# A two-layer attention model on one core: two norms moved from features on the partitions to tokens on the partitions

## The chip, the core and the metric

The kernel runs on one core of a Trainium2 chip. Its time is that of one execution on the device, in microseconds (us); the time of a version is the median of several timed runs. The engines are named as in the profile: PE is TensorE (PEld its weight loads), DVE is VectorE, ACT is ScalarE, POOL is GpSimd, SP is SyncE, which here only issues DMAs. [...]

## What is computed

`x` holds 16 batches of 256 tokens with 256 features. Two layers follow each other. Both have 16 heads of 16 features; all weights are inputs. Cut to what matters:

```python
# layer 0, conditioned by t = cond (16 x 64)
def rmsnorm(x, g, b):                       # g, b: t @ W + bias, one row per batch
    return g * x * rsqrt(mean(x * x, -1) + 1e-6) + b
x1 = x + attention(rmsnorm(x, g1, b1), Wq, Wk, Wv) @ Wo.T
f  = x1 + (silu(h @ gate.T) * (h @ hid.T)) @ out.T      # h = rmsnorm(x1, g2, b2)
x2 = x + f
# layer 1, masked attention, then a norm of its OUTPUT
out = attention(x2, Wq, Wk, Wv, mask) @ Wo.T
xn  = out / sqrt(mean(out * out, -1) + 1e-6) * rms_scale
result = x2 + xn * (1 + scale) + shift                  # scale, shift from cond
```

So three norms are computed for each batch: of the input (N below), of the sum after layer 0's attention (C in layer 0), and of layer 1's projected attention output (C in layer 1, finished in R). The change touches the first and the third.

## The kernel before

**Layout.** Almost everything has features on the partitions: `X` (all 16 batches, resident), `nrm`, `y`, `crm` are 128 x 512 tiles, two chunks of 128 features side by side with 256 tokens each. fp32 precision in the projections comes from splitting operands into a high and a low part (`xnh`, `xnl`, and so on) and multiplying three products.

**Pipeline.** The program is a software pipeline over steps s = -3 to 33. In step s, stage N norms batch s+3, A projects queries and keys of s+2, V and B1 project values and compute a first set of scores for the row maxima of s+1, B2 computes scores, exponentials and `values` (probabilities times V) of s, C divides, projects with `Wo` and norms s-1, C2 and C3 are the SwiGLU of layer 0, and R finishes the output of s-2 in layer 1. Batches 0 to 15 are layer 0, 16 to 31 the same batches in layer 1. Each step is eight slots g = 0 to 7; every engine runs its own list of operations slot by slot in the written order, and semaphores join them. Steps 3 to 12 and 19 to 28 are loops of two steps; the rest is unrolled. Layer 1 takes a short path, with only one half of the keys. N stages exist only in steps -3 to 12. Steps -3 and -2 are `lone`: nothing of attention runs beside them.

**A norm, before.** POOL squares the tile (`squares` for the input, L1386, into `nrm`; L1427 for the other two, into `dg`). TensorE sums the squares over the partitions with matmuls against a column of 1/256 (`mean_squares`, L762): four matmuls per norm (two token halves, two feature chunks), each of which the profile records twice, so eight records a norm. The result has tokens on partitions, one column per half. VectorE adds epsilon (`rsqrt`), POOL raises to -0.5 (L1384), VectorE multiplies the identity by the roots (`diagonals`, L1035), TensorE spreads the diagonals over the partitions with a matmul against ones (`broadcast_rstd`, L770, banks `bcN`, `bcC`, `bcR`), VectorE multiplies the tile by that (`normalize`, L1041), and ScalarE applies gain and shift per feature (`affine`). While both N and a C stage are in a step, `mean_squares` runs both norms in slot 5, sixteen records. In layer 1 it is slot 6.

**PSUM.** The banks `work0`, `work1` (and `acc` for some of layer 1) are dealt out in a fixed rotation that is worked out from `bank_uses`; a bank is opened by TensorE, and freed by the engine that reads it. `s1ps` holds the scores for the maxima, which VectorE reduces (L969) slot by slot; `s2ps` the second set of scores, whose operand `stack` is loaded from a scratch in DRAM that the split queries and keys were written to, together with the shift rows (the row maxima, `shift_split` on POOL, then transposed, copied and sent by SP at L504). `pvps` holds the output of `values` (L675): four heads at a time, each on 32 partitions of its own, with a V tile `vaug` of 32 columns per head: 16 features, a column of ones for the softmax sums, and zeros.

**Queues.** SP issues all loads and stores in order: in each step first the waits and the load of the next `X` batch, then the writes to scratch, the loads of `stack`, the shift rows, the store of the result. Layer 1's `y` is copied out of the `Wo` bank by ScalarE (L1287); its query projection is at L567 and follows `mean_squares` at the turn of a step.

Of the kernel before, what the change touches and what calls it, by code (L numbers as in the profile page):

```python
# [44 lines left out]
P = 128  # L45
B = 16
# [17 lines left out]
VW = 32  # L64
NEG = -1.0e38
# [52 lines left out]
def bank_uses(L):  # L118

    uses = []  # L120
    for g in range(SLOTS):
        if g == 0 and ramp(L):
            uses += ["Q"] * (L["A"] == 0) + ["ms"] * lone(L) + ["K"] * (L["A"] == 0)
# [20 lines left out]
        if g == ms_slot(L):  # L144
            uses.append("ms")
# [103 lines left out]
def build(nc, xT, w0, w_ffn, w_out, w1, condT, cond_w, cond_b, rms_scale, mask, maskT, yT):  # L249
    ctx = ExitStack()  # L250
    with ctx:
# [20 lines left out]
        vaug = [sb(f"vaug{i}", [P, TC, H, VW], F32) for i in range(2)]  # L272
# [25 lines left out]
        mean1 = sb("mean1", [P, 1], F32)  # L298
        cond = sb("cond", [P, CCH, B], F32)
# [31 lines left out]
        x_loaded = sem("x_loaded")  # L331
# [23 lines left out]
        sq_n = sem("sq_n")  # L355
# [9 lines left out]
        c_affine = sem("c_affine")  # L365
# [47 lines left out]
        def _(sp):  # L413
# [12 lines left out]
            load_x(0)  # L426
# [7 lines left out]
            sp.wait_ge(x_loaded, 16)  # L434
            load_x(1)
# [4 lines left out]
            load_raw(GATE)  # L440

# [31 lines left out]
            def step(st):  # L473
# [13 lines left out]
                x_before = held(16 * n_x)  # L487
                scratch_read = held(48 * (n_a - 1))
# [73 lines left out]
        def _(pe):  # L562
# [101 lines left out]
            def values(st, pair):  # L664
# [73 lines left out]
            def output_projection(st):  # L738
# [3 lines left out]
                project_T(bank, 3, oh, ol).then_inc(full, 1)  # L742
# [6 lines left out]
            def mean_squares(st):  # L749

                bank, full = open_bank(st, "ms")
                jobs = []
                if st.L["N"] == 0:
                    after(pe, sq_n, st.n(3) + 1)
                    jobs.append((nrm[:, :, :], 0))
                if st.L["C"] is not None:
                    after(pe, sq_c, st.n(-1) + 1)
                    jobs.append((dg[:, :, :].rearrange("p (c u) t -> p c (u t)", c=FC), 2))
                for src, col in jobs:
                    for t in range(TC):  # L760
                        for c in range(FC):
                            last = mm(bank[:, col + t:col + t + 1], src[:, c, P * t:P * (t + 1)],  # L762
# [761 lines left out]
```

## Time and profile before

| | |
|---|---|
| Time, median of 3 runs | 973.15 us (971.93 to 973.56) |
| Span of the profiled execution | 977.7 us (the page gives no time around it) |
| PE busy | 925.6 us, 95% |
| PEld busy | 784.7 us, 80% |
| DVE busy | 576.3 us, 59% |
| ACT busy | 527.9 us, 54% |
| POOL busy | 428.4 us, 44% |
| DMA | 91.31 MB, mean 93 GB/s |

Busy times are shares of the span of one execution, over all stages. The rows that say where the time is set are those of single stretches: the stage table gives for a stretch of time how long each engine was busy, the chain of waits follows back from the last instruction what released what, and the timeline lists an engine's instructions with their start and length.

### The profile page before, as it was taken

How to read it: one execution, taken by the hardware profiler on the slowest of the kernel's cores; microseconds unless marked ns; L12 is line 12 of the kernel's file. 1: busy time of each engine (PE TensorE's matmuls, PEld its weight loads, DVE VectorE, ACT ScalarE, POOL GpSimd, SP SyncE). 2: the span in 40 equal slices, each digit the busy share in tenths (PEclk: the TensorE clock that was granted, in tenths of full speed). 3: DMA queues.
4: the chain of work that ended last, by engine and by line, in shares of the span. 5: the costliest groups of instructions: out<-in, count | busy, mean ns of one | idle time of the engine just before them, and what ended most of it. 6: DMA issues, size and time to landing. Idle time of an engine off the chain costs nothing.

```text
span 977.7 us, 24519 instructions
## 1 busy us (share of the span) xinstructions
PE 925.6 (95%) x8228; PEld 784.7 (80%) x8228; DVE 576.3 (59%) x1141; ACT 527.9 (54%) x1110; POOL 428.4 (44%) x641
## 2 busy tenths in 40 slices
PE   8788999999999999999999999999998999999984
PEld 6355698898988889889888898898897777777752
DVE  3755556556565565655655666555546666667641
ACT  2346546545465465555654654554555666565652
POOL 2765344433444343434443343443443545454522
PEclk9788899999999999999999999999999999999997
DMA  4754423322233223322332134124234666666611
GB/s 132 181 136 109 93 67 69 84 67 45 65 75 76 65 59 71 86 45 65 75 76 65 45 79 108 34 67 107 53 83 124 156 164 163 169 160 168 167 47 36
DMA packets 89423, 91.31 MB, mean 93 GB/s; under 512 B 7984, under 2 KB 70224, under 8 KB 89360
## 3 DMA queue, kind: packets, MB, share of 16 engines
q1 hardware_dynamic: 89360, 90.50, 38.0%
q8 instruction: 36, 0.59, 0.3%
q14 instruction: 27, 0.22, 0.1%
HBM read 60.30 MB, written 29.36 MB: 92 GB/s over the span
## 4 chain that ended last, share of the span: by engine, by line
PE 84%; DVE 4%; POOL 4%; ACT 3%; issue 3%; DMA 1%; SPq 0%; POOLq 0%; DVEq 0%; ACTq 0%
PE work L567 14%; PE work L568 12%; PE work L569 12%; PE pvps L675 9%; PE s2ps L659 7%; PE s1ps L636 6%; PE work L762 4%; PE work L708 3%; PE acc L567 3%; PE acc L568 3%; PE acc L569 3%; PE s1ps L621 2%; PE work L770 2%; PE work L722 1%; DVE nmax L969 1%
## 5 line engine op out<-in xcount | busy, mean ns | idle before, releaser
L1161 ACT ACTIVATE E<-s2ps 128x512 f32<-128x512 f32 x384 | 215.1, 599 | 197.0 <-PE s2ps L659 128.9
L969 DVE TENSOR_REDUCE nmax<-s1ps 128x2 f32<-128x512 f32 x256 | 163.9, 682 | 26.4 <-PE s1ps L636 26.0
L1049 DVE SCALAR_TENSOR_TENSOR th<-th,work 128x256 f32<-128x256 f32 x128 | 54.0, 422 | 173.8 <-ACT th L1179 173.8
L567 PE MATMUL work<-xch,Gh 128*128 128x256 f32 x512 | 155.3, 303 | 0.0
L1473 POOL TENSOR_TENSOR hl<-hf,hh 128x256 fp32r<-128x256 f32 x128 | 94.8, 741 | 132.3 <-PE acc L569 78.1
L569 PE MATMUL work<-xch,Gl 128*128 128x256 f32 x512 | 147.1, 287 | 0.0
L568 PE MATMUL work<-xcl,Gh 128*128 128x256 f32 x512 | 147.1, 287 | 0.0
L659 PE MATMUL s2ps<-stack 100*128 100x256 bf16 x768 | 128.8, 276 | 2.6 <-ACT E L1161 1.4
L567 PEld LDWEIGHTS work<-xch,Gh 128*128 128x128 f32 x512 | 99.6, 195 | 8.2 <-issue 6.6
L962 DVE TENSOR_REDUCE nmax<-s1ps 128x4 f32<-128x512 f32 x128 | 85.4, 684 | 29.5 <-PE s1ps L621 29.4
L675 PE MATMUL pvps<-E,vaug 128*32 128x256 f32 x1536 | 99.0, 392 | 3.0 <-ACT E L1161 3.0
L568 PEld LDWEIGHTS work<-xcl,Gh 128*128 128x128 f32 x512 | 99.9, 195 | 0.3
L569 PEld LDWEIGHTS work<-xch,Gl 128*128 128x128 f32 x512 | 100.0, 195 | 0.0
L636 PE MATMUL s1ps<-stack 96*128 96x256 bf16 x512 | 82.8, 281 | 8.4 <-DVE nmax L969 7.8
L1179 ACT ACTIVATE th<-work 128x256 f32<-128x256 f32 x128 | 49.0, 383 | 70.1 <-PE work L569 70.1
L1356 POOL TENSOR_TENSOR kp<-rest,kp 128x512 bf16<-128x512 f32 x32 | 37.3, 1166 | 107.4 <-DVE rest L1010 48.6
L567 PE MATMUL work<-xnh,Wh 128*128 128x256 f32 x256 | 79.3, 310 | 2.9 <-DVE on L989 0.9
L1356 POOL TENSOR_TENSOR qp<-rest,qp 128x512 bf16<-128x512 f32 x32 | 37.2, 1163 | 98.4 <-ACT qp L1219 83.3
L659 PEld LDWEIGHTS s2ps<-stack 100*128 100x128 bf16 x768 | 67.6, 99 | 15.4 <-ACT E L1161 3.6
L675 PEld LDWEIGHTS pvps<-E,vaug 128*32 128x32 f32 x1536 | 44.1, 112 | 39.5 <-issue 9.7
L568 PE MATMUL work<-xnl,Wh 128*128 128x256 f32 x256 | 74.0, 289 | 0.0
L569 PE MATMUL work<-xnh,Wl 128*128 128x256 f32 x256 | 73.9, 289 | 0.0
(135 smaller groups left out, 2212.4 us busy)
## 6 DMA issues: line engine op xcount, KB each, us to landing
scr<-qp SPq DMA_DIRECT2D x64, 192.0 KB, 2.3
scr<-kp SPq DMA_DIRECT2D x64, 192.0 KB, 2.3
stack<-scr SPq DMA_DIRECT2D x64, 192.0 KB, 3.1
stack<-scr SPq DMA_DIRECT2D x96, 128.0 KB, 3.3
stack<-scr SPq DMA_DIRECT2D x32, 384.0 KB, 4.6
stack<-scr SPq DMA_DIRECT2D x32, 256.0 KB, 5.2
X<-xT SPq DMA_DIRECT2D x16, 256.0 KB, 4.6
stack<-scr SPq DMA_DIRECT2D x64, 64.0 KB, 3.2
```

Source lines behind the costliest of these rows:

```text
L567: mm(out, lh, rh, start=first, stop=False, skip_group_check=True)
L568: mm(out, lh, rl, start=False, stop=False, skip_group_check=True)
L569: return mm(out, ll, rh, start=False, stop=last, skip_group_check=True)
L636: last = mm(bank[:, T * i:T * (i + 1)], qst[par][0:PARTS, h, P * qh:P * (qh + 1)], kst[par][0:PARTS, h, :], start=st.L["B1"] == 0, stop=Tr ...
L659: last = mm(bank[:, T * i:T * (i + 1)], kst[par][0:ROWS, h, P * kh:P * (kh + 1)], qst[par][0:ROWS, h, :], start=not add_mask, stop=True, s ...
L675: last = mm(pvps[32 * i:32 * (i + 1), T * (j % 2):T * (j % 2 + 1)], v_of[:, kh, h, :], E[:, exp_slot(layer, st.full, h // 2, kh), T * (h % ...
L962: v.tensor_reduce(nmax[:, g // 4, :, 2 * (g % 4):2 * (g % 4) + 2], s1ps[g % 2][:, :].rearrange("p (q h t) -> p q h t", q=2, h=2), AX_X, AL ...
L969: v.tensor_reduce(nmax[:, g // 4, qh, 2 * (g % 4):2 * (g % 4) + 2], s1ps[u % 2][:, :].rearrange("p (h t) -> p h t", h=2), AX_X, ALU.max, n ...
L1049: v.scalar_tensor_tensor(th[:, i % 2, :], th[:, i % 2, :], 1.0, bank[:, 0:T], ALU.add, ALU.mult).then_inc(silu_ready, 1)
L1161: a.activation(E[:, exp_slot(st.L["B2"], st.full, g, kh), :], s2ps[g % 2 if short else u % 2][:, :], ACT.Exp, scale=SCORE_SCALE).then_inc( ...
L1356: p.tensor_tensor(parts[:, lo_at, :, :], rest[:, :, :], parts[:, 1, :, :], ALU.subtract).then_inc(low, 1)
L1473: p.tensor_tensor(hl[:, i % 2, :], hf[:, i % 2, :], hh[:, i % 2, :].bitcast(F32), ALU.subtract).then_inc(h_low, 1)
```

## The change

The input's norm (N) and layer 1's output norm (C in layer 1, finished in R) are computed with tokens on the partitions. The post-attention norm of layer 0 stays as it was.

- `x` is also passed in with tokens as rows (`x_rows`), and SP loads each batch so into a single tile `xt`, ahead of the load of `X`. At the start, `load_rows(0)` is first in SP's order, and `load_x(0)` comes behind the gate weights.
- The sums of squares are a fused multiply and row sum on VectorE (`mean_square_rows`): two per norm, one for each 128 tokens. `input_rows` stands in slot 2, `output_rows` in slot 5 of layer 1. POOL's `squares` go for these two norms, and so do their `mean_squares` on TensorE. In the lone steps three `busy` matmul groups stand where `mean_squares` was.
- The roots are one scalar per partition, so VectorE scales the rows (`scale_rows`), and TensorE turns the result back with four transposes (`turn_rows`) into the bank where the spread roots were. ScalarE applies gain and shift straight from that bank and frees it (`affine_rows`). VectorE's `normalize` and its diagonals go for these norms.
- In layer 1 the operands of `output_projection` change sides, so that `y` has tokens on the partitions.
- `vaug` has 17 columns per head instead of 32.

The diff, cut to its core:

```diff
@@ -141,7 +142,7 @@
             uses.append("bcR")
-        if g == ms_slot(L):
+        if g == ms_slot(L) and L["C"] == 0:
             uses.append("sh0")
@@ -269,7 +270,7 @@
-        vaug = [sb(f"vaug{i}", [P, TC, H, VW], F32) for i in range(2)]
+        vaug = [sb(f"vaug{i}", [P, TC, H, VA], F32) for i in range(2)]
@@ -296,6 +297,8 @@
+        xt = sb("xt", [P, TC, D], F32)
+        row_ms = sb("row_ms", [P, 4], F32)
@@ -415,6 +420,10 @@
+            def load_rows(n):
+                sp.dma_start(xt[:, :, :], x_rows[bass.ds(n * T, T), :].rearrange("(c p) d -> p c d", p=P))\
+                  .then_inc(xt_loaded, 16)
@@ -423,7 +432,7 @@
-            load_x(0)
+            load_rows(0)
             sp.dma_start(cT[:, 0, :], condT).then_inc(cond_in_loaded, 16)
@@ -431,13 +440,16 @@
-            sp.wait_ge(x_loaded, 16)
-            load_x(1)
             load_raw(GATE)
+            load_x(0)
+            sp.wait_ge(x_loaded, 16)
+            load_x(1)
+            sp.wait_ge(n_scaled, 1)
+            load_rows(1)
@@ -518,6 +531,9 @@
                 if L["N"] == 0 and st.s0 > FIRST + 1:
+                    after(sp, xt_loaded, x_before)
+                    after(sp, n_scaled, rows_scaled)
+                    load_rows(n_x)
                     load_x(n_x)
@@ -672,7 +688,7 @@
-                            last = mm(pvps[32 * i:32 * (i + 1), T * (j % 2):T * (j % 2 + 1)],
+                            last = mm(pvps[VW * i:VW * i + VA, T * (j % 2):T * (j % 2 + 1)],
@@ -739,7 +755,15 @@
                 b, k = st.bank("T2")
-                project_T(bank, 3, oh, ol).then_inc(full, 1)
+                if st.L["C"] == 0:
+                    project_T(bank, 3, oh, ol).then_inc(full, 1)
+                    return
+                for t in range(TC):
+                    for c in range(FC):
+                        last = mm3(bank[:, D * t:D * (t + 1)], oh[:, c, P * t:P * (t + 1)],
+                                   ol[:, c, P * t:P * (t + 1)], Wh[:, 3, c, :], Wl[:, 3, c, :],
+                                   c == 0, c == FC - 1)
+                last.then_inc(full, 1)
@@ -749,26 +773,30 @@
...
+            def turn_rows(st, use, rows_, scaled, count):
+                bank, full = open_bank(st, use)
+                after(pe, scaled, count)
+                for m in range(FC):
...
+                        last = nc.tensor.transpose(bank[:, T * m + P * t:T * m + P * (t + 1)],
+                                                   rows_[:, D * t + P * m:D * t + P * (m + 1)], ident[:, :])
@@ -814,7 +842,7 @@
                         if lone(L):
-                            mean_squares(st)
+                            busy(3)
@@ -857,13 +885,13 @@
                     if g == q_slot(L, 1):
                     if g == 1 and L["R"] is not None:
-                        broadcast_rstd(st, "bcR", 2)
+                        turn_rows(st, "bcR", flat(dg[:, :, :]), y_scaled, st.n(-2) - B + 1)
                     if g == 3 and L["V"] is not None and L["C"] != 1:
                     if g == 7 and L["N"] == 0:
-                        broadcast_rstd(st, "bcN", 0)
+                        turn_rows(st, "bcN", flat(nrm[:, :, :]), n_scaled, st.n(3) + 1)
                         if g >= 2:
@@ -1014,27 +1041,62 @@
                 n = st.n(-1)
+                after(dve, x_loaded, 16 * (n + 1))
...
+            def mean_square_rows(rows_, junk, first, done):
+                for t in range(TC):
+                    v.tensor_tensor_reduce(junk[:, D * t:D * (t + 1)], rows_[:, t, :], rows_[:, t, :], 1.0 / D, 0.0,
+                                           ALU.mult, ALU.add, row_ms[:, first + t:first + t + 1]).then_inc(done, 1)
+            def input_rows(st):
+                n = st.n(3)
+                after(dve, xt_loaded, 16 * (n + 1))
+                after(dve, n_lo, n)
+                mean_square_rows(xt, flat(nrm[:, :, :]), 0, row_ms_n)
+            def output_rows(st):
+                n = st.n(-1) - B
+                b, k = st.bank("Wo")
+                after(dve, work_free[b], k + 1)
+                b, k = st.bank("bcR") if st.L["R"] is not None else st.last().bank("bcC")
+                after(dve, work_full[b], k + 1)
+                after(dve, y_scaled, n)
+                mean_square_rows(y, flat(dg[:, :, :]), 2, row_ms_y)
+            def variances(st):
+                if st.L["N"] == 0:
+                    after(dve, row_ms_n, 2 * (st.n(3) + 1))
+                    after(dve, rstd_ready, st.n(3))
+                    v.tensor_scalar(var[:, 0:2], row_ms[:, 0:2], EPS, VAR_TOP, ALU.add, ALU.min).then_inc(var_n, 1)
...
+                if st.L["C"] == 1:
+                    after(dve, row_ms_y, 2 * (st.n(-1) - B + 1))
+                    after(dve, rstd_ready, st.n(3))
+                    v.tensor_scalar(var[:, 2:4], row_ms[:, 2:4], EPS, VAR_TOP, ALU.add, ALU.min).then_inc(var_y, 1)
+            def scale_rows(dst, rows_, first, done):
+                v.tensor_tensor(dst, rows_, rstd[:, first:first + 2][:, :, None].to_broadcast([P, TC, D]),
+                                ALU.mult).then_inc(done, 1)
+            def scale(st):
...
+                if st.L["C"] == 1:
+                    scale_rows(dg[:, :, :].rearrange("p (c u) t -> p c (u t)", c=TC), y[:, :, :], 2, y_scaled)
+                if st.L["N"] == 0:
+                    after(dve, row_ms_n, 2 * (st.n(3) + 1))
+                    scale_rows(nrm[:, :, :], xt[:, :, :], 0, n_scaled)
@@ -1062,8 +1124,9 @@
                         if lone(L):
-                            rsqrt(st)
-                            diagonals(st)
+                            input_rows(st)
+                            variances(st)
+                            scale(st)
@@ -1077,11 +1140,12 @@
                             o_split(st)
-                        if L["R"] is not None:
-                            after(dve, out_stored, 16 * (st.n(-2) - B))
-                            normalize(st, "bcR", crm[:, :, :], y[:, :, :])
+                        if L["N"] == 0 and not lone(L):
+                            input_rows(st)
+                    if g == 5 and L["C"] == 1:
+                        output_rows(st)
-                        rsqrt(st)
+                        variances(st)
@@ -1097,11 +1161,7 @@
                     if (g == 7 and L["C"] == 1) or (g == 6 and (L["N"] == 0 or L["C"] == 0) and not lone(L)):
-                        diagonals(st)
...
+                        scale(st)
@@ -1183,6 +1243,17 @@
+            def affine_rows(st, use, buf, gain, shift, b, done, count):
+                bank, free = opened(st, use)
+                for c, made in enumerate((done, free)):
+                    a.activation(buf[:, c, :], bank[:, c * T:(c + 1) * T], ACT.Identity,
+                                 scale=cond[:, gain + c, bass.ds(b, 1)],
+                                 bias=cond[:, shift + c, bass.ds(b, 1)]).then_inc(made, 1)
+                after(act, done, count)
+                bank_, k = st.bank(use)
+                after(act, free, k + 1)
@@ -1272,16 +1343,14 @@
                     if g == 2 and L["R"] is not None:
-                        b, k = st.bank("bcR")
-                        after(act, work_free[b], k + 1)
-                        affine(st, crm, C_SCALE, C_SHIFT, n - B, c_affine, 2 * (n + 1))
+                        after(act, out_stored, 16 * (n - B))
+                        affine_rows(st, "bcR", crm, C_SCALE, C_SHIFT, n - B, r_affine, n - B + 1)
                     if g == 3 and L["V"] is not None and L["C"] == 1:
                     if g == 3 and L["C"] == 1:
-                            b, k = st.bank("bcR")
-                            after(act, work_free[b], k + 1)
+                            after(act, y_scaled, st.n(-2) - B + 1)
                         a.copy(flat(y[:, :, :]), bank[:, :]).then_inc(free, 1)
@@ -1298,9 +1367,7 @@
                     if g == 7 and L["N"] == 0:
-                        b, k = st.bank("bcN")
-                        after(act, work_free[b], k + 1)
-                        affine(st, nrm, C_G1, C_B1, n, n_affine, 2 * (n + 1))
+                        affine_rows(st, "bcN", nrm, C_G1, C_B1, n, n_affine, n + 1)
                         a.copy(xnh[1 - st.par][:, :, :], nrm[:, :, :]).then_inc(n_hi, 1)
@@ -1379,15 +1446,18 @@
-                b, k = st.bank("ms")
-                after(pool, work_free[b], k + 1)
+                if st.L["N"] == 0:
+                    after(pool, var_n, st.n(3) + 1)
+                    after(pool, n_scaled, st.n(3))
...
+                if st.L["C"] == 1:
+                    after(pool, var_y, st.n(-1) - B + 1)
+                    after(pool, diag_ready, B)
+                    after(pool, y_scaled, st.n(-1) - B)
@@ -1411,19 +1480,16 @@
                     if g == q_slot(L):
-                    if g == 2 and L["N"] == 0 and not lone(L):
-                        squares(st)
                     if g == q_slot(L, 1):
                     if g == 4 and L["B1"] is not None and L["C"] == 1:
-                    if L["C"] is not None and g == (3 if L["C"] == 0 else 4):
+                    if L["C"] == 0 and g == 3:
-                        b, k = st.bank("bcR") if L["R"] is not None else \
-                            st.last().bank("bcN" if st.last().L["N"] == 0 else "bcC")
-                        after(pool, work_full[b], k + 1)
+                        if st.last().L["C"] == 0:
+                            b, k = st.last().bank("bcC")
+                            after(pool, work_full[b], k + 1)
                                         y[:, :, :], y[:, :, :], ALU.mult).then_inc(sq_c, 1)
                     if g == 4 and L["B1"] is not None and L["C"] != 1:
@@ -1438,7 +1504,9 @@
                     if g == 5 and L["R"] is not None:
-                        after(pool, c_affine, 2 * (n + 1))
+                        after(pool, r_affine, n - B + 1)
+                        b, k = st.bank("bcR")
+                        after(pool, work_free[b], k + 1)
                         p.tensor_tensor(crm[:, :, :], crm[:, :, :], xb(n - B), ALU.add).then_inc(out_ready, 1)
                     if g == ms_slot(L):
...
```

## Rows read from the trace of the kernel before

**Rows 1.** Stage table: stretch; length, busy us (count) per engine; clock, DMA share, GB/s.

```profile
110.00:570.00 460.00, 457.98 (x4097) 408.93 (x4096) 276.77 (x545) 254.26 (x557) 190.39 (x275) 0.98 0.29 68
570.00:720.00 150.00, 148.47 (x1384) 132.63 (x1382) 85.55 (x178) 78.47 (x176) 64.10 (x99) 1.00 0.32 77
770.00:920.00 150.00, 143.09 (x1428) 115.17 (x1426) 102.23 (x206) 94.47 (x185) 75.59 (x127) 1.00 0.66 165
```

**Rows 2.** Chain of waits: start us, length us, engine, tile, line, count.

```profile
178.36 1.68 PE work L762 x16
...
219.00 1.68 PE work L762 x16
...
300.23 1.68 PE work L762 x16
...
339.33 1.68 PE work L762 x16
...
614.88 0.79 PE work L762 x8
```

**Rows 3.** Stage table, low-clock stretches: first and last of five.

```profile
181.10:184.40 3.30, 3.30 (x18) 3.30 (x17) 0.81 (x2) 2.14 (x6) 1.50 (x2) 0.51 0.02 7
...
539.40:542.70 3.30, 3.30 (x18) 3.21 (x16) 1.10 (x3) 2.12 (x6) 1.48 (x2) 0.50 0.01 4
```

**Rows 4.** Chain of waits in layer 0, 308 to 318 us.

```profile
308.30 0.43 PE work L770 x2
...
312.19 1.86 PE pvps L675 x32
...
317.20 0.44 PE work L708 x4
```

**Rows 5.** VectorE groups by shape: line, operation | busy us, mean ns | idle.

```profile
L1035 DVE TENSOR_TENSOR dg<-ident,rstd 128x512 f32<-128x512 f32 x12 | 8.2, 680 | 0.0
...
L943 DVE SCALAR_TENSOR_TENSOR y<-y 128x256 f32<-128x256 f32 x1 | 0.4, 414 | 0.0
```

**Rows 6.** Timeline of VectorE in layer 0: start us, length us, operation.

```profile
325.12 1.28 DVE L969 TENSOR_REDUCE nmax<-s1ps 128x2 f32<-128x512 f32 x2
...
328.84 1.28 DVE L969 TENSOR_REDUCE nmax<-s1ps 128x2 f32<-128x512 f32 x2
```

**Rows 7.** Chain of waits in layer 1, 765 to 815 us.

```profile
765.94 2.82 DMA stack<-rows
...
798.11 0.12 PE work L567
...
812.34 1.02 PE work L762 x8
...
814.27 0.12 PE work L567
```

**Rows 8.** Timelines of SP's queue and TensorE, layer 1, 813 to 817 us.

```profile
813.53 0.73 SPq L504 DMA_DIRECT2D stack<-rows  x1
...
816.87 0.39 PE L659 MATMUL s2ps<-stack 100*128 100x256 bf16 x2
```

**Rows 9.** Timeline of all engines at the end, 966 to 972 us.

```profile
966.18 1.04 POOL L1427 TENSOR_TENSOR dg<-y 128x512 f32<-128x512 f32 x1 [9.70 <-ACT y L1287]
...
967.36 1.02 PE L762 MATMUL work<-mean,dg 128*128 128x1 f32 x8 [1.93 <-POOL dg L1427]
...
969.40 0.43 DVE L1035 TENSOR_TENSOR dg<-ident,rstd 128x256 f32<-128x256 f32 x1 [0.82 <-POOL rstd L1384]
...
969.98 1.19 PE L770 MATMUL acc<-dg,ones 128*128 128x256 f32 x2 [1.59 <-DVE dg L1035]
...
971.27 0.69 DVE L1041 TENSOR_TENSOR crm<-y,acc 128x512 f32<-128x512 f32 x1 [1.44 <-PE acc L770]
```

**Rows 10.** Timelines of POOL and VectorE in the ramp, at 22 us.

```profile
22.09 1.16 POOL L1356 TENSOR_TENSOR qp<-rest,qp 128x512 bf16<-128x512 f32 x1
22.15 1.38 DVE L1035 TENSOR_TENSOR dg<-ident,rstd 128x256 f32<-128x256 f32 x1 [0.82 <-POOL rstd L1384]
```

More of the change, by code:

```diff
@@ L64 @@
 VW = 32
+VA = DH + 1
 NEG = -1.0e38
@@ L487, in step @@
                 x_before = held(16 * n_x)
+                rows_scaled = held(n_x)
                 scratch_read = held(48 * (n_a - 1))
@@ L751, in mean_squares, with broadcast_rstd @@
                 bank, full = open_bank(st, "ms")
[L752 to L759, printed above, removed]
+                after(pe, sq_c, st.n(-1) + 1)
+                src = dg[:, :, :].rearrange("p (c u) t -> p c (u t)", c=FC)
+                for t in range(TC):
+                    for c in range(FC):
+                        last = mm(bank[:, 2 + t:3 + t], src[:, c, P * t:P * (t + 1)],
+                                  mean1[:, :], start=c == 0, stop=c == FC - 1, skip_group_check=True)
+                last.then_inc(full, 1)
+            def broadcast_rstd(st):
+                bank, full = open_bank(st, "bcC")
+                after(pe, diag_ready, st.n(-1) + 1)
+                mm(bank[:, 0:T], ones[:, :], dg[:, 2:4, :].rearrange("p a b -> p (a b)"),
+                   start=True, stop=True).then_inc(full, 1)
+            def turn_rows(st, use, rows_, scaled, count):
+                bank, full = open_bank(st, use)
+                after(pe, scaled, count)
+                for m in range(FC):
                     for t in range(TC):
-                        for c in range(FC):
-                            last = mm(bank[:, col + t:col + t + 1], src[:, c, P * t:P * (t + 1)],
-                                      mean1[:, :], start=c == 0, stop=c == FC - 1, skip_group_check=True)
+                        last = nc.tensor.transpose(bank[:, T * m + P * t:T * m + P * (t + 1)],
+                                                   rows_[:, D * t + P * m:D * t + P * (m + 1)], ident[:, :])
                 last.then_inc(full, 1)
-            def broadcast_rstd(st, use, col):
-                bank, full = open_bank(st, use)
-                after(pe, diag_ready, st.n(2 if use == "bcR" else 3) + 1)
-                mm(bank[:, 0:T], ones[:, :], dg[:, col:col + 2, :].rearrange("p a b -> p (a b)"),
-                   start=True, stop=True).then_inc(full, 1)
             def shift_transpose(st, half_):
@@ L825, in step @@
                             divide_out(st)
-                    if g == ms_slot(L):
+                    if g == ms_slot(L) and L["C"] == 0:
                         mean_squares(st)
@@ L1019, in attention_residual @@
                  .then_inc(free, 1)
-            def rsqrt(st):
-                lo = 0 if st.L["N"] == 0 else 2
-                hi = 4 if st.L["C"] is not None else 2
-                c = slice(lo, hi)
-                bank, free = opened(st, "ms")
-                v.tensor_scalar(var[:, c], bank[:, c], EPS, VAR_TOP, ALU.add, ALU.min).then_inc(free, 1)
-            def diagonals(st):
-                lo = 0 if st.L["N"] == 0 else 2
-                hi = 4 if st.L["C"] is not None else 2
-                c = slice(lo, hi)
-                after(dve, rstd_ready, st.n(3) + 1)
-                v.tensor_tensor(dg[:, c, :], ident[:, :][:, None, :].to_broadcast([P, hi - lo, P]),
-                                rstd[:, c][:, :, None].to_broadcast([P, hi - lo, P]), ALU.mult)\
-                 .then_inc(diag_ready, 1)
+            def mean_square_rows(rows_, junk, first, done):
+                for t in range(TC):
+                    v.tensor_tensor_reduce(junk[:, D * t:D * (t + 1)], rows_[:, t, :], rows_[:, t, :], 1.0 / D, 0.0,
+                                           ALU.mult, ALU.add, row_ms[:, first + t:first + t + 1]).then_inc(done, 1)
@@ new lines, in variances @@
+            def variances(st):
[3 more added lines that the diff above has]
+                    v.tensor_scalar(var[:, 0:2], row_ms[:, 0:2], EPS, VAR_TOP, ALU.add, ALU.min).then_inc(var_n, 1)
+                if st.L["C"] == 0:
+                    bank, free = opened(st, "ms")
+                    after(dve, rstd_ready, st.n(3))
+                    v.tensor_scalar(var[:, 2:4], bank[:, 2:4], EPS, VAR_TOP, ALU.add, ALU.min).then_inc(free, 1)
+                if st.L["C"] == 1:
+                    after(dve, row_ms_y, 2 * (st.n(-1) - B + 1))
+                    after(dve, rstd_ready, st.n(3))
+                    v.tensor_scalar(var[:, 2:4], row_ms[:, 2:4], EPS, VAR_TOP, ALU.add, ALU.min).then_inc(var_y, 1)
```

38 lines of the change are left out of this document (19 added, 19 removed).

## The prediction

> **What bounds the kernel.** I first read the stage table [rows 1]. In it the reader sees two regimes. From 110 to 570 us, layer 0 in its steady state, TensorE is busy for 457.98 of 460 us and VectorE for only 276.77. In layer 1, from 770 to 920 us, TensorE is still the fullest engine (143.09 of 150), but it does stand still at times, and the DMA engines move more than twice as many bytes. So in layer 0 a matmul that goes away shortens the step by its own length. In layer 1 it does so only until something else arrives last.
>
> Second, the chain of waits. It runs through TensorE nearly everywhere, and at regular distances it holds a run of `mean_squares` matmuls [rows 2]: sixteen records (1.68 us) while both norms are summed, eight (0.79 us) once no input is left to norm. Their starts also give the length of a step: 39.10 us (300.23 to 339.33), or 40.64 us (178.36 to 219.00). The longer steps are those with a stretch at half clock [rows 3]: five such stretches lie between 181 and 543 us, granted 0.50 to 0.51 (1.2 GHz instead of 2.4), and the rows in front of the first are the sixteen one-column matmuls that begin at 178.36.
>
> **Own time and median.** The page gives the span, 977.7 us, and nothing around it. The median of the timed runs is 973.15, so this execution is 4.55 us above it. I make the sum against the span, and carry the difference in microseconds over to the median.
>
> **Part 1, the input's norm in layer 0.** Removed from TensorE: eight of the sixteen records, 1.68 - 0.79 = 0.89 us a step [rows 2]. The two records that spread the inverse root over the partitions (0.43 us) become four transposes; four transposes take 0.44 us [rows 4], so that exchange is worth nothing. Batches 4 to 15 are normed in steps 1 to 12, where TensorE is saturated: 12 x 0.89 = 10.7 us.
>
> VectorE gets more. Out go one 512-element normalization and half of a diagonal; in come two row sums of 256 elements and one 512-element scaling. A 512-element product of two SBUF operands takes 0.680 us, and a 256-element operation with two fp32 SBUF operands 0.414 us [rows 5]. The fused sum itself doesn't occur in the trace. Its lower bound is those 0.414 us, its upper bound the 0.680 us of twice the elements; I take the lower, the row with the same element count and the same two operands. The Trainium skill (Vector Engine (DVE) Microarchitecture Reference, section 7, Points that are easy to get wrong) says that an operation of this family with two non-bf16 SBUF sources runs at half throughput. By that rule a pair would be an estimated 1.36 us instead of 0.83, but the 0.414 us row, of just such an operation, doesn't bear it out.
>
> The sums stand in slot 2, ahead of that slot's maxima. Those ran from 325.12 to 326.40, and the next slot's maxima start at 328.84 [rows 6]. TensorE may refill the score bank only behind them, so 2.4 us lie between, which covers a pair at either bound (0.83 or 1.36). So I cost this at nothing. Were the cover gone, each step would pay what exceeds it. The row load (256 KB more a step, queued on SP ahead of the load of `X`, behind a wait on a scaling of the step before) has until slot 2 to land, some 12.9 us after the step's first `values` group (312.19 to 325.12) [rows 4, 6]: nothing either. SP is not held up, as that scaling is in slot 6 and SP enters the next step at its end. The bank of the transposes is now freed by ScalarE instead of VectorE; it is reopened by the slot-0 matmuls of the next step, behind a `values` group (1.86 us) [rows 4] and two score groups, so nothing.
>
> **Part 2, the clock.** A slow step costs 40.64 - 39.10 = 1.54 us [rows 2], and there are five [rows 3]: 7.7 us. With eight records instead of sixteen, as in the steps from 570 to 720 us and in all of layer 1, the granted clock is 1.00 throughout [rows 1]. So I count all 7.7 us as gained; the other end is zero.
>
> **Part 3, layer 1's output norm.** TensorE loses the eight records of `mean_squares`, 1.02 us there, out of a step of 16.16 us (798.11 to 814.27) [rows 7]. The square that POOL makes for them goes too, and the query projection that follows can start sooner. The operands of `output_projection` change sides, with twelve matmuls of the same shape before and after: nothing. But another chain lies close behind. The shift rows of the next batch are issued by SP at 813.53, and the first score matmuls that need them start at 816.87 [rows 8]. Where that transfer ended a wait, it took 2.82 us [rows 7]; so it lands near 816.35, 0.52 us before it is wanted. Its place in time follows the key projection and the scratch round trip, not the removed matmuls. So the gain of a step lies between 0.52 and 1.02 us; I take 0.8, as TensorE has an idle moment behind those matmuls in which a late start is partly absorbed. Fifteen steps of this layer run in sequence: 15 x 0.8 = 12.0 us, between 7.8 and 15.3. VectorE gets two sums in slot 5 and a scaling of 0.68 us in slot 7, and loses a diagonal and a normalization of 0.69 us. Its 102.23 of 150 us [rows 1] leave room; queued behind the scaling, which waits for POOL's root, is the split of the next queries.
>
> **Part 4, tail and ramp.** The last batch runs alone. Out go the square (1.04), the sums (1.02) and the normalization (0.69); in come two row sums (0.83), and a scaling of 0.68 for a diagonal of 0.43; the spreading (1.19) becomes transposes at the same price [rows 5, 9]. Net 2.75 - 0.83 - 0.25 = 1.7 us. The first norms, in the ramp, are as exposed, but the second batch's rows are loaded only behind the first scaling: between 0 and 1.7 us, I take 1.0.
>
> **The narrower V tile** (17 columns instead of 32). Its matmuls take 1.86 us for 32 records [rows 4]. They are bounded by the 256 columns that stream, which stay; I take nothing. Below nothing: faster loading might give a few tenths a group, at most some 3 us in all. Above: the second rival.
>
> **Sum.** 10.7 + 7.7 + 12.0 + 1.7 + 1.0 = 33.1 us. 977.7 - 33.1 = 944.6 for the span, and 973.15 - 33.1 = 940.0 for the median.
>
> **Rivals.**
> First, layer 1 gives nothing: VectorE and the scratch round trip take the place of the sums. VectorE operations with two SBUF operands can be held up beside POOL: a 256-element diagonal took 1.38 us beside POOL's 1.16 us subtraction [rows 10], 0.9 us more than the 0.43 of [rows 9]. The new sums and scalings are all of this kind. The Trainium skill (SBUF — State Buffer, section Who interferes with whom) has this as a rule: VectorE with two SBUF inputs contends with a GpSimd instruction that reads SBUF; the row agrees. Held so in slot 5, the sums push that slot's maxima, and with them slot 7's scores, by about what the sums saved. Then 10.7 + 7.7 + 1.7 + 1.0 = 21.1 are left: 952.1 us. Against it: POOL's largest operation in that stretch, the square, goes.
>
> Second, slower: the `values` matmuls. Four of them share the array, each with 32 columns of its own; 1.86 us for 32 records is 58 ns each, far under what one takes. If 17 columns no longer fit that arrangement and they run one after another, a group costs four times as much. Layer 0 has 32 full groups and layer 1 counts as 16: 48 x 1.86 x 3 = 268 us more, 1208 us. It decides from a slowdown of 1.4 on, where the 33 us are gone. Against it: they still start at the same four partitions, and 17 is less than 32.
>
> Third, the clock stays as it is: eight one-column records with the transposes may still be followed by low stretches. Then 33.1 - 7.7 = 25.4: 947.8 us. Against it: the 1.00 of 570 to 720 us [rows 1].
>
> Fourth, it does nothing measurable, because the sums were covered all along. The saturated TensorE of [rows 1] speaks against this: 973 us.
>
> **Chances and range.** Forecast 0.62, layer 1 without gain 0.15, clock unchanged 0.15, `values` slower (or another new wait of that size) 0.05, no effect 0.03. The first three are faster: 0.92. The range goes from 933 (15.3 instead of 12.0, 0.7 more in the ramp, 3 from the V tile) to 957 (the two rivals at 952.1 and 947.8 in part together). What can be told from no change here is about 0.2%, 2 us.
>
> **What would show it.** In the profile after: in layer 0, runs of eight records at steps of 38.2 us (39.10 - 0.89), all alike, and a granted clock of 1.00 in 110 to 570 us; in layer 1, no run of `mean_squares` at all, steps near 15.4 us, and waits of the score matmuls on the shift rows' transfer where there were almost none. The fused sum's row near 0.42 us. `values` groups still 1.86 us. It is wrong if steps of layer 0 shorten by less than 0.7 us, if TensorE begins to wait for VectorE's maxima, or if low-clock stretches remain in mid-kernel.

## The result, and the profile after

| | before | after |
|---|---|---|
| Time, median (four runs each) | 973.26 us (971.93 to 973.56) | 950.68 us (948.71 to 952.00) |
| Ratio | | 0.9758 [0.9728, 0.9787] |
| Span of the profiled execution | 977.7 us | 949.3 us |
| PE, PEld, DVE, ACT, POOL busy | 925.6, 784.7, 576.3, 527.9, 428.4 us | 889.9, 744.7, 597.1, 526.7, 401.7 us |

The change gained 22.6 us, where 33.1 were forecast: the direction and the range held, the size was too large by 10.5 us. The two profiles are 28.4 us apart, so 5.8 us of the miss lie between profile and median (experiment 1), and 4.7 in the terms of the sum.

The stage table of the kernel after, with the columns of [rows 1], which it answers:

```profile
110.00:570.00 460.00, 457.94 (x4208) 406.16 (x4200) 295.95 (x619) 263.29 (x581) 191.03 (x278) 1.00 0.32 77
570.00:720.00 150.00, 146.72 (x1360) 130.30 (x1352) 87.22 (x185) 75.86 (x169) 61.65 (x97) 1.00 0.30 72
770.00:920.00 150.00, 140.01 (x1393) 106.31 (x1392) 107.94 (x238) 96.76 (x189) 68.62 (x124) 0.98 0.63 158
```

The clock of layer 0 is 1.00 now instead of 0.98, with TensorE as full as before. In the last stretch it is 0.98 instead of 1.00: half clock shows up there now, behind 900 us.

To split the difference by stage I use one ScalarE instruction that occurs once per step, the copy into the V tile (`vaug`). I call its occurrences marks, and use the 4th, 16th, 19th, 30th and 32nd. Their start and length in us, in the timeline of the kernel before:

```profile
132.07 0.59 ACT L1198 COPY vaug<-work 128x512 f32<-128x512 f32 x1 [2.01 <-PE work L569]
...
607.67 0.59 ACT L1198 COPY vaug<-work 128x512 f32<-128x512 f32 x1 [2.01 <-PE work L569]
...
712.88 0.59 ACT L1198 COPY vaug<-work 128x512 f32<-128x512 f32 x1 [0.79 <-PE work L569]
...
906.47 0.58 ACT L1198 COPY vaug<-work 128x512 f32<-128x512 f32 x1
...
937.20 0.58 ACT L1198 COPY vaug<-work 128x512 f32<-128x512 f32 x1
```

and in that of the kernel after:

```profile
129.22 0.59 ACT L1269 COPY vaug<-work 128x512 f32<-128x512 f32 x1 [2.01 <-PE work L585]
...
587.65 0.59 ACT L1269 COPY vaug<-work 128x512 f32<-128x512 f32 x1 [2.01 <-PE work L585]
...
692.79 0.59 ACT L1269 COPY vaug<-work 128x512 f32<-128x512 f32 x1 [0.79 <-PE work L585]
...
877.53 0.59 ACT L1269 COPY vaug<-work 128x512 f32<-128x512 f32 x1
...
910.72 0.59 ACT L1269 COPY vaug<-work 128x512 f32<-128x512 f32 x1
```

The same five marks in the profiles of the experiments give the last four columns (us). The forecast's terms are dealt out by where the removed matmuls stood in the kernel before. Of the twelve steps of part 1 the first lies ahead of mark 4, so 0.9 of the 10.7 belongs to the ramp. Of the fifteen steps of part 3, eleven lie between marks 19 and 30, two between 30 and 32, and two in the tail.

| stage | before | after | gained | forecast | input only | layer 1 only | after, again | rows early, again |
|---|---|---|---|---|---|---|---|---|
| ramp, to mark 4 | 132.07 | 129.22 | 2.85 | 1.0 + 0.9 | 125.81 | 131.99 | 129.08 | 124.72 |
| layer 0, marks 4 to 16 | 475.60 | 458.43 | 17.17 | 9.8 + 7.7 | 458.33 | 475.41 | 458.26 | 458.26 |
| turn, 16 to 19 | 105.21 | 105.14 | 0.07 | 0 | 105.12 | 105.12 | 105.10 | 105.10 |
| layer 1, 19 to 30 | 193.59 | 184.74 | 8.85 | 8.8 | 192.73 | 185.58 | 185.49 | 183.05 |
| emptying, 30 to 32 | 30.73 | 33.19 | -2.46 | 1.6 | 31.65 | 31.78 | 34.18 | 29.13 |
| tail | 40.50 | 38.58 | 1.92 | 1.7 + 1.6 | 39.16 | 37.52 | 36.69 | 37.84 |

The emptying pipeline gives back 2.46 us of what layer 1 had gained. TensorE's timeline in the kernel after (the wait before an instruction stands in brackets):

```profile
898.25 1.06 PE L691 MATMUL pvps<-E,vaug 128*17 128x256 f32 x16 [0.74 <-ACT E L1221]
900.02 0.40 PE L637 MATMUL s1ps<-stack 97*128 97x128 bf16 x4 [0.71 <-DMA stack<-scr]
901.62 0.39 PE L675 MATMUL s2ps<-stack 100*128 100x256 bf16 x2 [1.21 <-DMA stack<-rows]
```

and the stage table there, two us at a time:

```profile
898.00:900.00 2.00, 1.06 (x16) 0.37 (x16) 0.97 (x3) 0.79 (x2) 1.25 (x4) 1.00 0.83 205
900.00:902.00 2.00, 0.77 (x8) 0.60 (x9) 0.69 (x1) 0.00 (x0) 0.00 (x0) 1.00 1.00 277
902.00:904.00 2.00, 2.00 (x16) 1.43 (x14) 1.01 (x4) 0.60 (x1) 0.00 (x0) 0.62 1.06 188
904.00:906.00 2.00, 1.02 (x5) 0.57 (x4) 0.95 (x2) 0.84 (x2) 0.00 (x0) 0.50 0.50 111
906.00:908.00 2.00, 2.00 (x13) 1.86 (x12) 0.00 (x0) 0.56 (x1) 0.00 (x0) 0.50 0.05 14
```

TensorE waits 1.21 us for the shift rows and is busy for 1.83 of 4 us; then the granted clock goes to 0.50. Why the rows are late stands in the chain of waits of a steady step (start, length; SPq L470 is SP's issue of the `stack` reads):

```profile
787.65 0.32 SPq L470
...
789.89 0.43 SPq L470
...
790.42 2.93 DMA stack<-rows
...
793.49 0.39 PE s2ps L675 x2
```

SP issues six reads of `stack` first, then the rows: they leave at 790.42, land 2.93 us later, and the matmul starts at 793.49. In [rows 8], by the prediction's estimate, the rows landed just before they were wanted; with TensorE's work shortened they end the wait.

Last, VectorE in slot 2, which carries the new sums. Each takes 128 x 256 elements to one value per partition (128x1), which is read out behind it (timeline after):

```profile
313.36 0.42 DVE L1052 CUSTOM_DVE_ANT_0 nrm<-xt 128x256 f32<-128x256 f32 x1
313.70 0.08 DVE L1052 DVE_READ_ACCUMULATOR2_ANT row_ms<- 128x1 f32 x1
313.70 0.95 DVE L1052 CUSTOM_DVE_ANT_0 nrm<-xt 128x256 f32<-128x256 f32 x1
314.58 0.07 DVE L1052 DVE_READ_ACCUMULATOR2_ANT row_ms<- 128x1 f32 x1
314.58 1.27 DVE L996 TENSOR_REDUCE nmax<-s1ps 128x2 f32<-128x512 f32 x2
```

and POOL beside it:

```profile
313.43 0.94 POOL L1541 TENSOR_TENSOR hl<-hf,hh 128x256 fp32r<-128x256 f32 x1
```

The first sum, which starts ahead of POOL's operation, takes 0.42 us; the second, beside POOL, 0.95. TensorE refills the score bank here:

```profile
316.38 0.61 PE L652 MATMUL s1ps<-stack 96*128 96x256 bf16 x4
```

### The profile page after: what moved, and what is told of

It is laid out like the page before. It is cut to its first block and busy times, and to the rows that moved or that the text cites. A ratio compares the mean times of both kernels' runs of the same rounds, so it can differ in the third digit from the quotient of the medians.

```text
span 949.3 us, 24392 instructions
## 1 busy us (share of the span) xinstructions
PE 889.9 (94%) x8042; PEld 744.7 (78%) x8042; DVE 597.1 (63%) x1259; ACT 526.7 (55%) x1110; POOL 401.7 (42%) x609
## 5 line engine op out<-in xcount | busy, mean ns | idle before, releaser
L583 PE MATMUL work<-xch,Gh 128*128 128x256 f32 x512 | 152.0, 297 | 0.0
L1541 POOL TENSOR_TENSOR hl<-hf,hh 128x256 fp32r<-128x256 f32 x128 | 97.1, 759 | 123.7 <-PE acc L585 74.9
L584 PE MATMUL work<-xcl,Gh 128*128 128x256 f32 x512 | 144.8, 283 | 0.0
L585 PE MATMUL work<-xch,Gl 128*128 128x256 f32 x512 | 144.6, 282 | 0.0
L583 PEld LDWEIGHTS work<-xch,Gh 128*128 128x128 f32 x512 | 97.4, 190 | 8.0 <-issue 6.8
L691 PE MATMUL pvps<-E,vaug 128*17 128x256 f32 x1536 | 96.3, 384 | 2.2 <-ACT E L1221 2.2
L584 PEld LDWEIGHTS work<-xcl,Gh 128*128 128x128 f32 x512 | 97.8, 191 | 0.0
L585 PEld LDWEIGHTS work<-xch,Gl 128*128 128x128 f32 x512 | 97.7, 191 | 0.0
L583 PE MATMUL acc<-hh,Uh 128*128 128x256 f32 x256 | 72.7, 284 | 0.0
```

The source lines that it names most:

```text
L583: mm(out, lh, rh, start=first, stop=False, skip_group_check=True)
L584: mm(out, lh, rl, start=False, stop=False, skip_group_check=True)
L585: return mm(out, ll, rh, start=False, stop=last, skip_group_check=True)
L691: last = mm(pvps[VW * i:VW * i + VA, T * (j % 2):T * (j % 2 + 1)], v_of[:, kh, h, :], E[:, exp_slot(layer, st.full, h // 2, kh), T * (h % ...
L1541: p.tensor_tensor(hl[:, i % 2, :], hf[:, i % 2, :], hh[:, i % 2, :].bitcast(F32), ALU.subtract).then_inc(h_low, 1)
```

## The experiments

**1. The kernel before, once more** (no edit).

> The kernel before once more, to see an execution of it near its median. The shown profile of before lasted 977.7 us, which is 28.4 us longer than the profile after, while the medians differ by only 22.6 us. Theory A: the five low-clock stretches between 181 and 543 us belong to that one execution, and the timed ones have few of them; then this profile has a span near 971 us and at most one such stretch in 110 to 570 us, and the clock term of the prediction (7.7 us) is not in the medians. Theory B: the stretches are in every execution; then the span is near 977 us with five stretches again, and the missing 6 us must lie in the kernel after, in layer 1 or the tail.

Measured: 974.25 us over ten runs (970.48 to 978.67), against 974.75 in the runs of the same kernel beside it. The profiled execution took 977.73 us, its span 975.5. The stage table of five stretches at the places of [rows 3]:

```profile
178.80:182.10 3.30, 3.30 (x19) 3.24 (x17) 1.14 (x2) 1.85 (x5) 1.83 (x2) 0.52 0.02 5
...
537.10:540.40 3.30, 3.30 (x19) 3.30 (x18) 1.13 (x3) 2.46 (x6) 1.52 (x2) 0.54 0.00 1
```

Theory A is not borne out: all five are there again, in the same five steps. That the median contains them is likely, but not shown, as this execution too lay 3.5 us above the median of its runs. Executions of this kernel differ by 8 us, and its first profile was a long one. With the 2.2 us that lie here between span and time, it took an estimated 979.9 us, 6.6 above the median of 973.26, and the one of the kernel after (951.32) 0.6 above its own. That difference makes up the 5.8 us between 28.4 and 22.6.

**2. The input's norm alone.** Layer 1 goes back to squares, `mean_squares`, diagonals and `normalize`, and to the old order of operands in `output_projection`; the narrow V tile stays. Cut from the edit:

```diff
-                if st.L["C"] == 1:
-                    scale_rows(dg[:, :, :].rearrange("p (c u) t -> p c (u t)", c=TC), y[:, :, :], 2, y_scaled)
...
+                        if L["R"] is not None:
+                            after(dve, out_stored, 16 * (st.n(-2) - B))
+                            normalize(st, "bcR", crm[:, :, :], y[:, :, :])
...
```

> The change without its layer 1 part: only the input's norm is moved, layer 1's output norm is as before. Theory: layer 0's steps are 38.2 us (39.10 less 0.87), layer 1's steps go back to 16.1 us. From the steps of the two profiles the layer 1 part is worth 12 steps x 0.73 = 8.8 us and 1.9 us in the tail, so this version should take 950.7 + 10.7 = 961.4 us. Rival: layer 1's part gains nothing in the end, because clock stretches and new waits give it back; then this version takes about 951 to 953 us.

Measured: 955.03 us. That is neither the theory's 961.4 nor the rival's 951 to 953. It is 19.7 us below the 974.75 beside it (ratio 0.981 [0.9745, 0.9875], so anything from 12 to 25 us), where the forecast's terms for this part are 10.7 + 7.7 + 1.0 = 19.4. Layer 0 is 458.33 us between the marks, as in the kernel after, and layer 1 has its old steps of 16.0 to 16.1 us.

**3. Layer 1's norm alone**: the other half of the diff. The input's norm is as in the kernel before; the narrow V tile stays.

> Only layer 1's output norm is moved; the input's norm is as before (the narrow V tile stays). Theory A (the two parts add up, and part 3 is worth what the difference of the kernel after and the input-only version says, 955.0 - 950.7 = 4.3 us): about 974.3 - 4.3 = 970 us. Theory B (part 3 and the tail are worth what their steady steps say, 12 x 0.73 + 1.9 = 10.7 us, and the input-only version met fewer low-clock stretches than the kernel after): about 963.6 us. In both, layer 0 has steps of 39.10 us with the low-clock stretches of before.

Measured: 963.99 us, 10.0 below the 974.01 beside it, as theory B has it. The forecast had 12.0 + 1.7 = 13.7 for it. Layer 0 takes 475.41 us between the marks, against 475.60 before: the narrow V tile, which this version has, is worth nothing there, as forecast. Alone the two parts add up to 29.7 us; together, each time against runs of before beside them, they gave 22.6, 27.5 (974.01 - 946.49) and 28.2 (977.10 - 948.88).

**4. The shift rows earlier in SP's queue, in layer 1.**

```diff
                     read_stack(par, 0)
+                    if L["A"] == 1 and L["B1"] == 1:
+                        rows_in(0)
                     read_stack(par, 1)
                 load_swap(6)
-                if L["B1"] is not None:
+                if L["B1"] is not None and not (L["A"] == 1 and L["B1"] == 1):
                     rows_in(0)
```

> The kernel after, with SP's order changed in layer 1: the shift rows of the first half are sent after three of the six stack reads, not behind all six. Theory: since the change, layer 1's step is set by the landing of these rows. They are ready at 789.74 us, but SP issues them only at 790.42, behind the reads; about 0.65 us is lost there in each step, so the step falls from 15.36 to about 15.05 us, until TensorE's own work decides: 12 to 14 steps x 0.3 = about 4 us faster than the kernel after, near 946.5 us. Rival: another wait of the same length stands behind (the split of the keys, the reads that now come later); then nothing changes, 950.7 us within 1.5.

Measured: 939.89 us, 10.8 below the 950.68 of the kernel after, where the theory had about 4. The two ran apart, so I ran both again beside each other:

> The version with the earlier shift rows again, on the same chip as the kernel after. Its first run was 10.8 us faster than the kernel after, though its steady steps were only 0.03 us shorter (15.33 against 15.36). Theory A: the rows' wait costs little in a steady step but stalls TensorE at the turn into layer 1 (1.2 us) and again as the pipeline empties, and the stall there is followed by a stretch at half clock; then this version is 6 to 11 us faster than the kernel after here too, with no low clock between 900 and 912 us. Theory B: the difference was another chip or other low-clock stretches; then the two lie within 3 us.

Measured: 940.11 us (938.39 to 942.07), the kernel after 946.49 (expected was 950.7 within 2, so it came out 4.2 lower). The 6.4 us between them are at the lower end of theory A. TensorE's waits from 780 to 890 us, in total, times, longest, in the kernel after:

```profile
PE work L583 <- DVE rest L1037: 2.4, 7, 0.4
PE s2ps L675 <- DMA stack<-rows: 0.9, 4, 0.2
```

and in this version:

```profile
PE work L585 <- DVE rest L1039: 2.5, 7, 0.4
PE work L726 <- ACT oT L1233: 1.3, 7, 0.2
```

The rows' wait is gone, and ScalarE's copy of `oT` has taken its place: the steady step stays (15.36 us in both, mean of the six steps from mark 23 to 29). The gain sits in the single stalls. The step at the turn into layer 1, from mark 22 to 23, takes 15.46 us instead of 16.66 in the kernel after beside it, and the last one before mark 32 takes 13.77 instead of 18.84.

**5. The same in one step only**, with the kernel after beside it as a mark.

```diff
+                    if st.s0 == 29:
+                        rows_in(0)
...
-                if L["B1"] is not None:
+                if L["B1"] is not None and st.s0 != 29:
                     rows_in(0)
```

> The earlier shift rows in one single step, 29, the last that reads a stack; all other steps of layer 1 as in the kernel after. There the score matmuls waited 1.21 us for the rows, at 900.4 to 901.6 us, and the granted clock fell to 0.50 right behind. Theory: that one stall and the half clock behind it are most of what the reordering gains: no low clock between 898 and 911 us, the two steps behind it 29 to 30 us instead of 33 to 34, and the time 4 to 6 us below the kernel after on the same chip. Rival: the gain comes from the other steps, and this version lies within 2 us of the kernel after.

> The kernel after, as the mark for the two versions beside it on this chip: 946 to 951 us, with a stall on the shift rows near 900 us and low clock behind it.

Measured: 943.78 us (940.58 to 947.35) against 948.88 (944.73 to 951.16), 5.1 less. The ranges overlap, but the traces agree with the theory. The stretch from mark 30 to 32 is 29.58 us instead of 32.12, and the tail 35.74 instead of 38.54. With the rows early in every step the stretch is 29.42 and 29.13 us in the two profiles, but the tail 35.61 and 37.84, so how much of the tail's part belongs to this edit is not shown. The stage table of this version at the same work as above:

```profile
896.00:898.00 2.00, 1.14 (x17) 0.37 (x16) 1.54 (x4) 0.82 (x3) 1.08 (x3) 1.00 0.64 183
898.00:900.00 2.00, 1.76 (x20) 1.57 (x20) 1.22 (x3) 1.13 (x2) 0.44 (x2) 1.00 0.89 248
900.00:902.00 2.00, 1.02 (x9) 0.63 (x8) 1.28 (x4) 0.84 (x2) 0.00 (x0) 1.00 1.00 260
```

No wait for the rows, and the clock stays at 1.00, on to 912 us. One DMA issue moved in one step brings most of what moving it in every step of layer 1 had brought (6.4 us).

**6. Sixteen records again.**

```diff
+                for t in range(TC if st.L["N"] == 0 else 0):
+                    for c in range(FC):
+                        mm(bank[:, t:1 + t], src[:, c, P * t:P * (t + 1)],
+                           mean1[:, :], start=c == 0, stop=c == FC - 1, skip_group_check=True)
```

> The kernel after, with sixteen one-column records of mean_squares again in the steps that norm an input (the second eight write columns that nobody reads). Theory A (the sixteen records bring the low-clock stretches): 12 x 0.89 = 10.7 us more for the records, plus 1.5 us for each low-clock stretch between 110 and 570 us, up to five: 961 to 969 us, and the profile shows such stretches directly behind the records. Theory B (they have nothing to do with it): 961 us, with a granted clock of 1.00 from 110 to 570 us.

Measured: 962.01 us. The step is 39.10 us again, and two stretches at half clock are back in layer 0, in steps of 40.60 us:

```profile
411.50:414.80 3.30, 3.30 (x18) 3.25 (x18) 1.01 (x3) 1.94 (x6) 1.47 (x2) 0.54 0.01 4
452.20:455.50 3.30, 3.30 (x18) 3.08 (x17) 1.05 (x3) 1.84 (x5) 1.63 (x2) 0.50 0.01 4
```

The time alone decides nothing, as both theories allow 961 us; the two stretches speak for theory A, but there are two instead of five. The records take part, and what decides in which steps stays open.

**7. More work for VectorE in slot 2, and in slot 5 of layer 1** (four, and two, products into a spare tile).

```diff
+                for i in range(4):
+                    after(dve, spare_done, 4 * n + i - 1)
+                    v.tensor_tensor(spare[i % 2][:, :], xt[:, i % 2, :], xt[:, i % 2, :], ALU.mult).then_inc(spare_done, 1)
                 mean_square_rows(xt, flat(nrm[:, :, :]), 0, row_ms_n)
```

> The kernel after with four more 256-element products on VectorE in slot 2, ahead of the row sums (into a spare tile that nobody reads): 4 x 0.42 = 1.7 us, up to 2.2 where POOL runs beside them. The sums with their read-outs take 0.42 + 0.95 = 1.4 us there now, and 2.4 us was the cover in the prediction. Theory (that cover is right): the step grows by what exceeds it, 1.4 + 1.7 - 2.4 = 0.7 us, 12 x 0.7 = 8 us, and TensorE shows waits on the maxima. Rival: the cover is larger, as TensorE holds two banks of scores: 950.7 us within 2.

Measured: 968.61 us, 22.1 above the kernel after beside it, where the theory had 8. A layer 0 step is 39.33 us, 1.1 more instead of 0.7, which makes 11.6 us between the marks 4 and 16. The ramp, where nothing was counted, is 7.5 us longer in the two profiles (136.54 us instead of 129.08). The rest is not placed, as this profile took 3.9 us less than the median of its runs. TensorE's waits from 180 to 520 us show what was free of them before:

```profile
PE s1ps L654 <- DVE nmax L998: 2.4, 12, 0.2
PE work L585 <- DVE y L1047: 1.3, 8, 0.2
```

> The kernel after with two more 256-element products on VectorE in slot 5 of layer 1, ahead of the output's row sums: 0.83 us, as much as the sums themselves. In the kernel after VectorE stands idle for 1.53 us ahead of that slot's first maxima, but behind the sums only 0.16 us pass until the next scores are there. Theory (slot 5 has no cover left, the prediction's first rival one pair of operations away): the step of 15.36 us grows by 0.5 to 0.8 us, 11 to 14 steps, 6 to 11 us in all. Rival (layer 1 has room, the step is TensorE's own work with its two short waits): no change within 2 us.

Measured: 962.45 us against 948.88, 13.6 more, where the theory had 6 to 11. The shortest steps are 16.46 us, 1.1 above the 15.36, and the waits from 780 to 890 us:

```profile
PE s1ps L639 <- DVE nmax L991: 8.3, 6, 1.4
```

The theory's sign holds, its size was too small: a wait on the maxima reaches 1.4 us for 0.83 us of work. Part of the rest is the clock. Four steps took 17.9 to 18.2 us, and each has a stretch at half clock, which the kernel after does not have in these steps; the stage table of two of them, clock third from the end:

```profile
794.00:798.00 4.00, 3.71 (x22) 3.13 (x26) 2.71 (x6) 0.63 (x2) 2.60 (x6) 0.61 0.93 232
846.00:850.00 4.00, 4.00 (x33) 3.17 (x30) 2.32 (x6) 1.18 (x2) 2.09 (x6) 0.57 1.03 237
```

Slot 5 had no cover left, so the first rival was one pair of operations away.

## Why the prediction was right, and where it was not

**Layer 0.** Right. The step went from 39.10 to 38.23 us, 0.87 for the 0.89 of the records. The fused sum took 0.42 us (0.41 in experiment 7, with POOL idle), the lower of the two bounds, with a read-out of 0.08 that I had not seen coming. The Trainium skill's rule of half throughput (Vector Engine (DVE) Microarchitecture Reference, section 7) would have made it an estimated 0.68; the trace disagrees for this operation. The Trainium skill's other rule (SBUF — State Buffer, section Who interferes with whom), that VectorE with two SBUF inputs contends with a GpSimd instruction that reads SBUF, agrees with the trace: 0.95 us beside POOL.

The cover was mis-sized, without harm. "2.4 us lie between" was taken to the start of the next maxima. The true end is TensorE's refill, which in the kernel before began at 328.15; from 326.40 [rows 6] that is 1.75 us. The pair takes 1.22 (313.36 to 314.58), and 0.53 are left (315.85 to 316.38). Experiment 7 put 1.36 us on top (in its profile the products and the pair take 2.58), over that by 0.83, and the step grew by 1.1; the last 0.3 are not placed.

**The clock.** Right in layer 0: five stretches, in the same five steps, in three traces with sixteen records (before, again, layer 1 only), none with eight, two when the records came back. Its 7.7 us are in the 17.17 of the table: eleven steps at 0.87 make 9.6 of them and leave 7.6. But the records are not all that brings half clock: experiment 8 has it in layer 1, where TensorE sums no squares at all.

**Layer 1.** This is the step that failed: "Fifteen steps of this layer run in sequence: 15 x 0.8 = 12.0 us". The 0.8 was close: the steady steps gained 0.73 (16.09 to 15.36). The eleven steps from mark 19 to 30 make 8.85 us, 0.8 each, because three uneven ones at the turn (1.66, 2.16 and -1.09) lift the mean a little. The other four of the fifteen are steps in which the pipeline empties. Two of them, between marks 30 and 32, lost 2.46 us instead of gaining 1.6, and with that the layer came to 6.4 us where thirteen steps were to give 10.4; the last two lie in the tail. The mechanism was named (the rows follow the scratch round trip), but I priced it as a slack that caps the gain of a step. I did not ask what the wait does where TensorE has little else to do: there it is 1.21 us, and half clock follows it. Experiment 5 takes this stall away, and the half clock goes with it; the two steps then take 29.58 us, 1.15 less than before, so most of the forecast's 1.6 is there. The rows are not the only wait that half clock can follow: in the version with the input's norm alone TensorE ran at 0.50 from 904 to 906 us, behind a wait of 0.8 us for ScalarE and none for the rows.

**Tail and ramp.** The tail's 1.92 is near the 1.7 of part 4 by luck: two steps of part 3 lie in it too, so 3.3 were forecast for it. For the last batch itself TensorE's waits and sums ahead of the spreading took 1.93 + 1.02 + 1.59 = 4.54 us in [rows 9]; now it waits 3.43 us for the scaled rows, which gains 1.1. The ramp gained more than its upper bound of 1.7 + 0.9: 2.85 here, and 124.7 to 129.1 us in seven more traces of the same ramp, against 130.1 to 132.1 in three of the old one. The clock does not account for it: over the first 110 us it was 0.87 before and 0.85 after, and 0.79 in the second, shorter ramp of before. What did stays open.

**Profile and median.** I made the sum against an execution 4.55 us above the median, and carried it over in microseconds. Experiment 1 puts that execution about 6.6 us above. Which of its parts an ordinary execution lacks isn't settled, as no profile of before caught one at its median, and both show all five stretches of layer 0. Nor is it all that one execution's doing: in the two later sets of runs the medians are 27.5 and 28.2 us apart, almost as far as the two profiles.

**The rivals.** The time fell close to the first one's 952.1, but not by its mechanism: layer 1 gained 0.73 in a steady step, and from 780 to 890 us no wait of TensorE's score matmuls ended with VectorE until work was added. The second is excluded: the `values` matmuls took 384 ns a record in the mean, against 392. The third, with its 947.8, is near in time too, but the granted clock of layer 0 is 1.00 in every profile with eight records. The fourth is excluded by the 22.6 us.

## What to carry to other kernels

Count a gain per step only over the steps that are full; for those that fill and empty a pipeline, look for the wait that becomes visible there, and at the clock behind it. Measure a cover to the instruction that is really held up (TensorE's refill), not to the next instruction of the engine that gets the work. When an engine's work shortens, look at the queue order of the transfer that comes last: here a version with one DMA issued earlier takes 940.11 us, 0.9648 [0.9619, 0.9677] of the kernel before.

## What was not expected of the hardware

TensorE fell to half clock without having paused: in [rows 3] it is busy for the whole 3.30 us, and it was so ahead of the first stretch too (5.20 of 5.20 us from 175.0 to 180.2, the sixteen one-column records among them). One stall of about 1 us in an emptying pipeline was followed by several us at half clock, and the version without it was 5.1 us faster. Executions of one program on one chip spread by 8 us (970.48 to 978.67), and in the kernel after by 8 as well (942.28 to 950.70 over six runs).
